# The convolution of the next token tile issued between the groups of the current tile's matmul

**Profile.** How to read it: one execution, slowest core, us unless ns; L and a number is a source line. 1 busy time by engine, 2 the same in 40 slices (tenths; PEclk the granted TensorE clock), 3 DMA queues, 4 the chain that set the end, 5 groups by cost and what they waited for, 6 DMA issues and landing times.

```text
span 1944.7 us, 17458 instructions; the slowest of 8 cores (1915.1 to 1944.7 us)
## 1 busy us (share of the span) xinstructions
PE 1376.7 (71%) x6280; PEld 615.8 (32%) x6372; DVE 464.8 (24%) x985; ACT 221.4 (11%) x514; POOL 58.8 (3%) x83
## 2 busy tenths in 40 slices
PE   0043548039959597468999967799999487999970
PEld 0012534012323233232444424234444241444430
DVE  2332213023000000635200034531000535200025
ACT  0010005010000000250000004200000160000000
POOL 3000001000000000000000000000000000000000
PEclk9999998568979798787999987789999697999995
DMA  4000015940799996071634402444433061653404
GB/s 85 7 6 10 1 13 66 188 136 1 127 191 227 195 194 147 1 216 58 240 136 175 128 1 34 183 173 174 173 109 108 1 194 45 238 173 110 150 1 173
DMA packets 72938, 222.95 MB, mean 115 GB/s; under 512 B 10821, under 2 KB 60085, under 8 KB 68470
## 3 DMA queue, kind: packets, MB, share of 16 engines
q0 software_dynamic: 58544, 154.10, 33.3%
q1 hardware_dynamic: 14310, 67.73, 9.2%
HBM read 205.32 MB, written 67.43 MB: 140 GB/s over the span
## 4 chain that ended last, share of the span: by engine, by line
PE 57%; DMA 13%; DVE 12%; another core or an unknown queue 9%; issue 4%; ACT 3%; POOL 1%; DVEq 1%; SPq 0%; ACTq 0%; POOLq 0%
PE ps L954 38%; DMA wtb<-WT 6%; DVE bnbuf L105 5%; DMA uTb<-uT 3%; PE ps L912 2%; PE ps L958 2%; PE ps L914 2%; PE ps L961 1%; PE ps L794 1%; DMA o<-outf 1%; DVE r1b L105 1%; PE ps L796 1%; DVE nt L105 1%; PE ps L821 1%
## 5 line engine op out<-in xcount | busy, mean ns | idle before, releaser
L954 PE MATMUL ps<-wtb,r1b 128*128 128x512 bf16 x3884 | 892.0, 386 | 68.9 <-DVE wtb L105 62.8
L954 PEld LDWEIGHTS ps<-wtb,r1b 128*128 128x128 bf16 x3968 | 383.2, 99 | 571.1 <-issue 144.5
L105 DVE CAST scr<-ps 128x512 bf16<-128x512 f32 x64 | 44.2, 691 | 606.7 <-PE ps L961 603.3
L110 ACT CAST scr<-ps 128x512 bf16<-128x512 f32 x64 | 37.5, 586 | 980.8 <-PE ps L961 839.8
L827 PE MATMUL ps<-uTb,bandb 128*128 128x256 bf16 x128 | 38.0, 297 | 151.3 <-DVE r1b L105 151.3
L105 DVE BATCH_NORM_STATS2 bnbuf<-scr 128x6 f32<-128x512 bf16 x128 | 88.8, 694 | 13.4 <-ACT carry L110 0.5
L105 DVE TENSOR_TENSOR wtb<-wtb,eyeb 128x128 bf16<-128x128 bf16 x32 | 7.2, 225 | 324.2 <-DMA wtb<-WT 321.7
L105 DVE CAST r1b<-ps 128x256 bf16<-128x256 f32 x128 | 54.3, 425 | 115.6 <-PE ps L833 106.5
L105 DVE TENSOR_SCALAR outf<-scr,bnagg,sigcol 128x1024 f32<-128x1024 bf16 x64 | 52.0, 812 | 99.3 <-DMA o<-outf 97.3
L110 ACT CAST carry<-ps 128x256 bf16<-128x256 f32 x128 | 47.7, 373 | 239.6 <-PE ps L823 226.5
L821 PE MATMUL ps<-carry,pstat 128*128 128x256 bf16 x128 | 38.2, 298 | 43.4 <-DMA uTb<-uT 27.0
(11 more groups left out here) (534 smaller groups left out, 887.8 us busy)
## 6 DMA issues: line engine op xcount, KB each, us to landing
wtb<-wscr POOLq DMA_DIRECT2D x24, 4096.0 KB, 15.1
wtb<-WT POOLq DMA_DIRECT2D x8, 4096.0 KB, 51.7
wscr<-wtb SPq DMA_DIRECT2D x8, 4096.0 KB, 17.9
o<-outf SPq DMA_DIRECT2D x64, 512.0 KB, 2.7
uTb<-uT POOLq DMA_DIRECT2D x16, 1024.0 KB, 14.5
g<-cvb_re POOLq DMA_DIRECT2D x1, 1024.0 KB, 7.5
g<-cvb_im POOLq DMA_DIRECT2D x1, 1024.0 KB, 11.5
catb<-CatA POOLq DMA_DIRECT2D x1, 288.0 KB, 7.8
```

The source lines that it names most:

```text
L105: t = sy.inc("V", fn(*a, **kw))
L110: t = sy.inc("S", fn(*a, **kw))
L954: T.matmul(ps[bi][0:128, 0:512], r1b[:, it * TT + tb * 128: it * TT + (tb + 1) * 128], wtb[par][:, it * 512:(it + 1) * 512], start=(it == ...
```

**Timings so far.**

- time, median of 2 runs: 1946.67 us (1945.79 to 1947.55)
- profiled execution, its own time: 1945.78 us
- its span on the slowest core (others 1915.1 to 1937.1): 1944.7 us
- TensorE matmuls busy: 1376.7 us (71%)
- VectorE busy: 464.8 us (24%)
- ScalarE busy: 221.4 us (11%)
- VectorE statistics of the second layer norm, 128 pieces: 88.8 us
- convolution's evictions on VectorE (128x256, x128): 54.3 us
- stores of the output, x64, 512 KB each, landing after: 2.7 us median

**Task.**

```python
# S4: a convolution along the 4096 channels, its kernel K from the DPLR parameters
y = irfft(rfft(u, n=2*L) * rfft(K, n=2*L), n=2*L)[..., :L] + D[0] * u
x = layernorm(u + y)
# FFN with LoRA experts, mixed by gates (E = 4, R = 8)
base  = einsum('bsi,oi->bso', x, W) + b                  # 4096 x 4096
gates = softmax(einsum('bsi,ei->bse', x, Wr))
proj  = einsum('bsi,eri->bser', x, A)
mix   = einsum('bse,bseo->bso', gates * 2.0, einsum('bser,eor->bseo', proj, Bm))
out   = layernorm(x + base + mix)
```

**Modification.** The convolution becomes a generator, `conv_gen`. Within the big matmul of tile t a step of tile t+1's convolution is issued after every second group. It writes to a second copy of the activations (`r1x`), works on 512 columns at a time instead of two halves of 256, has its evictions and squares on ScalarE alone, and sums channels with f32 additions on VectorE (`accS`, `accQ`) in place of matmuls with a column of ones. To make room in on-chip memory, the output pieces go from 1024 to 512 columns, the normalisation's from 2048 to 1024, and the LoRA matrix is loaded slice by slice. The big matmul keeps banks 5 to 7 (three), the convolution has banks 0 to 4. Tile 0's first two weight loads are issued ahead of its convolution instead of after step 11.

```diff
+        def conv_gen(t, war):
+            rb = r1x[t % 2]
+            sy.waits("V", [bank_r.get("accT")] + war)
+            vch(V.memset, accS[:, :], 0.0)
+            vch(V.memset, accQ[:, :], 0.0)
+            sy.waits("T", t_ssm + [bank_r.get("carrynxt0")])
+            for c in range(16):
...
+                T.matmul(ps[4][0:128, 0:512], pstat[:, :], carry[cur][:, :], start=True, stop=False)
+                T.matmul(ps[4][0:128, 0:512], win_sb[:, 0:128], uTb[:, slA], start=False, stop=False)
+                cmt = sy.inc("T", T.matmul(ps[4][0:128, 0:512], win_sb[:, 128:256], uTb[:, slB], start=False, stop=True))
...
+                T.matmul(ps[biA][0:128, 0:512], band0b[:, :], uTb[:, slA], start=True, stop=False)
+                amt = sy.inc("T", T.matmul(ps[biA][0:128, 0:512], wout_sb[:, 0:128], carry[cur][:, :], start=False, stop=True))
...
+                T.matmul(ps[biB][0:128, 0:512], band1b[:, :], uTb[:, slA], start=True, stop=False)
+                T.matmul(ps[biB][0:128, 0:512], band0b[:, :], uTb[:, slB], start=False, stop=False)
+                bmt = sy.inc("T", T.matmul(ps[biB][0:128, 0:512], wout_sb[:, 128:256], carry[cur][:, :], start=False, stop=True))
...
+                cv = sch(S.copy, carry[nxt][:, :], ps[4][0:128, 0:512])
...
+                evA = sch(S.copy, rb[:, rsA], ps[biA][0:128, 0:512])
+                sqA = sch(S.square, uTb[:, slA], rb[:, rsA])
...
+                evB = sch(S.copy, rb[:, rsB], ps[biB][0:128, 0:512])
+                sqB = sch(S.square, uTb[:, slB], rb[:, rsB])
...
+                sy.waits("V", [evA, evB])
+                vch(V.tensor_add, accS[:, :], accS[:, :], rb[:, rsA])
+                vch(V.tensor_add, accS[:, :], accS[:, :], rb[:, rsB])
+                sy.waits("V", [sqA, sqB])
+                vch(V.tensor_add, accQ[:, :], accQ[:, :], uTb[:, slA])
+                vch(V.tensor_add, accQ[:, :], accQ[:, :], uTb[:, slB])
+                if c == 4:
+                    uq_tok[2] = u_dma(t, 2, [sy.tok("T"), sy.tok("S"), sy.tok("V")])
+                if c == 8:
+                    uq_tok[3] = u_dma(t, 3, [sy.tok("T"), sy.tok("S"), sy.tok("V")])
+                yield
...
         def ln2_norm(pend, t_sc):
...
-                for hf in range(4):
+                for hf in range(8):
                     op = outf[hf % 2]
                     sy.waits("V", [bank_w.get(("outf", hf % 2))])
...
+                scr_tb[tb] = t_of
...
+            if t == 0:
+                w_dma(0, 0)
+                w_dma(0, 1)
+                bmt_dma(0)
+                bmt_dma(1)
+                conv_state[0] = conv_gen(0, [sy.tok("YB")])
+            while conv_state[0] is not None:
+                conv_pump()
...
-                    bi = (os * 4 + tb) % 8
+                    gidx = os * 4 + tb
+                    bi = 5 + gidx % 3
...
                     if (os + tb) % 2 == 0:
-                        sy.waits("V", [bank_w[bi], bank_r.get("scr16")])
+                        sy.waits("V", [bank_w[bi], scr_tb.get(tb)])
                         ev = vch(V.tensor_copy, dst, ps[bi][0:128, 0:512])
                     else:
-                        sy.waits("S", [bank_w[bi], bank_r.get("scr16")])
+                        sy.waits("S", [bank_w[bi], scr_tb.get(tb)])
                         ev = sch(S.copy, dst, ps[bi][0:128, 0:512])
                     bank_r[bi] = ev
+                    if t + 1 < ntile:
+                        if gidx == 1:
+                            conv_state[0] = conv_gen(t + 1, [sy.tok("T"), sy.tok("S"), sy.tok("V")])
+                        if gidx % 2 == 1:
+                            conv_pump()
+                        if gidx == 31:
+                            conv_pump()
```

More of the change, by code:

```diff
@@ L112, in sch @@
             return t
-        for k in ["GS", "GP", "GG", "GU0", "GU1", "GW0", "GW1", "GH0", "GH1",
+        for k in ["GS", "GP", "GG", "GB0", "GB1", "GU0", "GU1", "GW0", "GW1", "GH0", "GH1",
                   "YB", "YS0", "YS1", "YO0", "YO1", "YW0", "YW1"]:
@@ L131, in build_nc @@
         opdcol = sb("opdcol", [128, 1], F32)
-        ztile = sb("ztile", [1, 128], F32)
+        accS = sb("accS", [128, TT], F32)
+        accQ = sb("accQ", [128, TT], F32)
+        ztile = accS[0:1, 0:128]
         Vstack = sb("Vstack", [64, 8], F32)
         tc = sb("tc", [64, 2], F32)
-        vct_re = sb("vct_re", [64, 64], F32); vct_im = sb("vct_im", [64, 64], F32)
-        ccre = sb("ccre", [128, 32], F32); ccim = sb("ccim", [128, 32], F32)
-        ft = sb("ft", [64, 448], F32)
         biasrb2 = sb("biasrb2", [1, D4], BF16)
         onesrb = sb("onesrb", [1, 128], BF16)
+        win_sb = sb("win_sb", [128, 256], BF16)
+        wout_sb = sb("wout_sb", [128, 256], BF16)
+        pstat = sb("pstat", [128, 128], BF16)
+        band0b = sb("band0b", [128, 128], BF16)
+        band1b = sb("band1b", [128, 128], BF16)
+        carry = [sb(f"carry{i}", [128, TT], BF16) for i in range(2)]
+        _scms = [nc.sbuf_tensor("vct_re", [64, 64], F32), nc.sbuf_tensor("vct_im", [64, 64], F32),
+                 nc.sbuf_tensor("ccre", [128, 32], F32), nc.sbuf_tensor("ccim", [128, 32], F32),
+                 nc.sbuf_tensor("ft", [64, 448], F32), nc.sbuf_tensor("jj", [128, 128], F32),
+                 nc.sbuf_tensor("hank0", [128, 128], F32), nc.sbuf_tensor("hank1", [128, 128], F32)]
+        vct_re, vct_im, ccre, ccim, ft, jj, hank0_, hank1_ = [cm.__enter__() for cm in _scms]
+        hankb = [hank0_, hank1_]
         for i, n in enumerate(["lam_re", "lam_im", "p_re", "p_im", "q_re",
@@ L209, in build_nc @@
         t_vstack = sy.tok("V")
[L211 to L219, removed]
         sy.waits("G", [sy.tok("V"), sy.tok("S")])
@@ L401, in kpath @@
                 sy.wait("S", bm)
-                t_band0 = sch(S.copy, bandb0[:, :], ps[4][0:128, 0:128])
+                t_band0 = sch(S.copy, band0b[:, :], ps[4][0:128, 0:128])
                 sy.waits("T", [hg1])
@@ L405, in kpath @@
                 sy.wait("S", bm1)
-                t_band0 = sch(S.copy, bandb1[:, :], ps[5][0:128, 0:128])
+                t_band0 = sch(S.copy, band1b[:, :], ps[5][0:128, 0:128])
                 yield
@@ L677, in build_nc @@
         t_ssm = [t_band0, t_wo, t_ps, t_zc, sy.tok("V"), sy.tok("S")]
-        r1b = sb("r1b", [128, NCH * TT], BF16)
+        for _cm in reversed(_scms):
+            _cm.__exit__(None, None, None)
+        r1x = [sb(f"r1x{i}", [128, NCH * TT], BF16) for i in range(2)]
         scr16 = sb("scr16", [128, NCH * TT], BF16)
         wtb = [sb(f"wtb{i}", [128, NCH * 512], BF16) for i in range(2)]
-        outf = [sb(f"outf{i}", [128, 1024], F32) for i in range(2)]
+        outf = [sb(f"outf{i}", [128, 512], F32) for i in range(2)]
         catb = sb("catb", [128, NCH * 36], BF16)
-        bmtb = sb("bmtb", [32, D4], BF16)
+        bmt2 = sb("bmt2", [32, 1024], BF16)
         eyeb = sb("eyeb", [128, 128], BF16)
@@ L697, in build_nc @@
         sigcol4 = sb("sigcol4", [128, 4], F32)
[L698 to L699 removed]
+        nt = sb("nt", [128, 1024], BF16)
+        ntf = sb("ntf", [128, 512], F32)
         projf = ntf[0:32, 0:TT]
[L701 removed]
+        m_row = outf[0][0:1, 0:TT]
+        ginv2 = m_row[0:1, 0:TT]
+        geexp = outf[1][0:4, 0:TT]
         gates4 = geexp
@@ L722, in build_nc @@
         ln2_pend = None
+        scr_tb = {}
+        bmt_tok = {}
+        bmt_war = {}
+        conv_state = [None, None, None, None, None, None, None]
+        def conv_gen(t, war):
[5 more added lines that the diff above has]
+            for c in range(16):
+                cur, nxt = c % 2, (c + 1) % 2
+                biA, biB = c % 2, 2 + c % 2
+                slA = slice(((2 * c) % 16) * TT, ((2 * c) % 16 + 1) * TT)
+                slB = slice(((2 * c + 1) % 16) * TT, ((2 * c + 1) % 16 + 1) * TT)
+                rsA = slice((2 * c) * TT, (2 * c + 1) * TT)
+                rsB = slice((2 * c + 1) * TT, (2 * c + 2) * TT)
+                sy.waits("T", [uq_tok[c // 4]])
+                sy.waits("T", [bank_r.get("psC"), bank_r.get(4)])
+                T.matmul(ps[4][0:128, 0:512], pstat[:, :], carry[cur][:, :], start=True, stop=False)
+                T.matmul(ps[4][0:128, 0:512], win_sb[:, 0:128], uTb[:, slA], start=False, stop=False)
+                cmt = sy.inc("T", T.matmul(ps[4][0:128, 0:512], win_sb[:, 128:256], uTb[:, slB], start=False, stop=True))
+                bank_w["psC"] = cmt
+                sy.waits("T", [bank_r.get(biA)])
+                T.matmul(ps[biA][0:128, 0:512], band0b[:, :], uTb[:, slA], start=True, stop=False)
+                amt = sy.inc("T", T.matmul(ps[biA][0:128, 0:512], wout_sb[:, 0:128], carry[cur][:, :], start=False, stop=True))
+                bank_w[biA] = amt
+                sy.waits("T", [bank_r.get(biB)])
+                T.matmul(ps[biB][0:128, 0:512], band1b[:, :], uTb[:, slA], start=True, stop=False)
+                T.matmul(ps[biB][0:128, 0:512], band0b[:, :], uTb[:, slB], start=False, stop=False)
```

(130 more changed lines are left out.)

139 lines of the change are left out of this document (13 added, 126 removed).

**Outcome.** Run time went up by 3.5%.

| | before | after |
|---|---|---|
| time, median | 1945.72 us (10 runs) | 2014.93 us (11 runs) |
| ratio after to before, 95% interval | | 1.0352 (1.032 to 1.0383) |
| span of the slowest core, profiled | 1944.7 us | 2006.0 us |
| TensorE matmuls busy | 1376.7 us | 1318.3 us |
| VectorE busy | 464.8 us | 581.9 us |

The change made the kernel slower by 3.5%; TensorE has less to do and still the span is 61 us longer. (One run of each kernel, 2090.35 and 2152.75 us, fell in a second, slower state of the chip; the ratio leaves them out.)

A forecast was written before the change was run, and what follows sets the result against it. It took TensorE as the bound in tiles 1 and 2 and weight loads in tile 0. Sum: 1946 - 180 + 56 + 75 + 14 + 20 + 12 + 15 = 1958 us, range 1885 to 2010.

The forecast's parts named there:

- Removing three convolution stages: Tiles 1 to 3: three stages of 60 us, in which TensorE mostly waits, leave the path; about -180 us.
- The stall behind the output norm: Big matmul, three tiles: TensorE stalls some 25 us each until VectorE's copy frees the first of three banks; +75 us.
- The convolution's matmuls: Tiles 1 and 2, where TensorE is the bound: 16 interleaved steps add 28 us a tile; +56 us.
- Tile 0's phase: Tile 0's big matmul: two more quarters of uT load there, their issue waiting on VectorE behind the loads; +20 us.
- The tail and the first convolution: After the last tile the end grows by 14 us; at the start, two weight loads ahead of tile 0's convolution add 12.
- Smaller pieces in normalisation and the drain: Smaller normalisation pieces and draining the accumulations were to add 15 us.
- The fast side: Half-size stores land nearly twice as fast, stalls shrink to 10 us each, tile 0 hides its additions; about 1885 us.

**Why the prediction was wrong.**

The prediction said 1958 us, no clear change, with a range of 1885 to 2010; measured were 2014.93 us and a ratio of 1.0352 (1.032 to 1.0383).

**The main cause of the outcome.** The interleaving works, and the room for it was bought too dearly: the output is stored in half-width pieces, which make VectorE's output norm 45 us long instead of 31 to 33 us, and the big matmul has three accumulator banks, whose first one is freed only behind that norm. So TensorE stands still for 27 to 29 us in three tiles and the tail is 16 us longer. With 1024-wide pieces put back (and the bias row cut to 512 columns to make room), the changed kernel fell from a ratio of 1.0352 to 1.0076: 54 of the 69 us lost. With three banks alone put into the kernel before, it took 3.2% more. With the interleaving alone taken out of the changed kernel, it took about 123 us more. With the narrow pieces and the three banks kept, but the first evictions of tiles 1 to 3 and all of tile 0 moved from VectorE to ScalarE, and one weight load held back until the norm was through, the ratio was 1.001, and the stalls of tiles 1 to 3 fell to 4.5 to 7 us.

**Removing three convolution stages, put at -180 us: right.** Measured were -175 us.

**The stall behind the output norm, put at 25 us in three tiles: right in mechanism.** It was 27 to 29 us. The norm was put at 43 to 46 us and took 45.1. Less the 16 to 18 us in which TensorE has groups, that gives 25 to 30 us, and the sum took the lower end. The price in the phase is some 31 us a tile, not 25: that is how much longer tile 3's phase was, which has no convolution in it. Part of it is TensorE's clock, which goes between two levels, 1.2 and 2.4 GHz (0.50 and 1.00 of full speed below). After a pause in tile 1 a group of 32 matmuls took 9.47 us where one without a pause took 7.07. The granted clock was 0.73 in the 45 us of that norm and 0.95 over the whole phase; in the kernel before it was 0.95 and 0.99 in the same stretches:

```profile
918.60:963.80 45.20, 18.66 (x77) 7.48 (x77) 17.49 (x33) 3.60 (x6) 0.00 (x0) 0.73 0.47 179
1959.40:2006.00 46.60, 0.00 (x0) 0.00 (x0) 17.47 (x32) 0.00 (x0) 0.00 (x0) 0.50 0.48 180
```

```profile
910.80:954.90 44.10, 43.88 (x186) 18.16 (x191) 12.99 (x17) 0.12 (x1) 0.89 (x1) 0.95 0.69 265
1913.80:1944.60 30.80, 0.00 (x0) 0.00 (x0) 13.00 (x16) 0.00 (x0) 0.00 (x0) 0.50 0.68 273
```

(Stretches of VectorE's output norm in tile 1 and in the tail, the changed kernel first: length, busy us of TensorE, its weight loads, VectorE, ScalarE, GpSimd, clock, DMA share, GB/s.) TensorE was busy 43.9 of 44.1 us during the norm before, and 18.7 of 45.2 us after. In the tail, where it does nothing, the clock stood at 0.50 in both kernels. The second row of each pair shows the stores by themselves: 180 GB/s in half-width pieces, 273 in full ones.

**The convolution's matmuls, put at 28 us in each of tiles 1 and 2: right for these tiles, forgotten in tile 0.** Without the interleaving the phases of tiles 0, 1 and 2 were 30, 27 and 28 us shorter. The prediction charged tile 0 nothing for these matmuls, as that tile waits for weights. But the weights have two buffers, so a load of a slice starts only when TensorE has finished with the slice two before it. What is added to TensorE's work then pushes the loads back too, and doesn't fall into the wait. Counted from the start of the phase, the loads of slices 4 and 6 were issued after 92 and 177 us in the kernel before, after 126 and 225 us in the changed one, and after 115 and 204 us in the changed one without the interleaving. A load itself took less time than before, 43.8 instead of 51.7 us.

**Tile 0's phase, put at +20 us for two more loads of uT: this step failed.** It grew by 47.5 us. The term left out the convolution's matmuls and the three banks, and its premise was off as well: GpSimd's timeline shows one more load of uT in the phase, three instead of two (before first, then after). That their issue waits behind VectorE was right, but it held nothing up in this trace: the weight load behind each of them still waited 7.5 to 8.0 us for TensorE.

```profile
644.97 0.88 POOL L119 DMA_DIRECT2D uTb<-uT  x1
699.51 0.88 POOL L119 DMA_DIRECT2D uTb<-uT  x1
```

```profile
600.47 0.91 POOL L119 DMA_DIRECT2D uTb<-uT  x1 [51.32 <-DVE accQ L105]
609.09 1.68 POOL L119 DMA_DIRECT2D wtb<-WT  x1 [7.71 <-PE ps L756]
...
699.40 0.91 POOL L119 DMA_DIRECT2D uTb<-uT  x1 [54.52 <-DVE accQ L105]
...
797.30 0.92 POOL L119 DMA_DIRECT2D uTb<-uT  x1 [53.40 <-DVE accQ L105]
```

Taking the interleaving out, and with it both the convolution's matmuls and all three loads, made the phase 30 us shorter. Three banks put into the kernel before made it 14 us longer, since VectorE waits for a weight slice ahead of its copies, and eight banks had hidden that. Together they are 44 of the 47.5 us. Over all eight cores the phase took 309.5 to 315.9 us before, 345.1 to 361.6 after, 321.2 to 335.7 without the interleaving and 319.5 to 329.1 with three banks alone, so neither effect is the spread between cores. How the 30 us split between matmuls and loads stays open, as no run took out one of them alone.

**The tail and the first convolution, put at +14 and +12 us: right,** with 15.8 and 15.3 us. For the second the stretch up to the first row operation stands, which took 410.8 to 423.1 us on the eight cores before and 425.5 to 440.7 after. Smaller pieces in normalisation and the drain were put at 15; outside the phases it was 5.

The sum was 12 above the time before, where 61 was measured between the two profiles: tile 0 lacked 28 us (47.5 against 20) and the stalls 19 (three times 31 against 75), and the other terms nearly cancel. Both large misses were costs put too low: tile 0 was charged for one addition of three, and a stall at the low end of its own range and without the slower clock behind it.

**The fast side, stores that land nearly twice as fast: didn't happen.** Median us from issue to landing, before and after:

```profile
DMA to landing us min/median/max: 2.6/2.7/15.9
```

```profile
DMA to landing us min/median/max: 2.0/2.1/3.3
```

Half the bytes took 0.6 us less of 2.7. The line through the two points has a part of 1.5 us that doesn't shrink with the size. With the 1024-wide pieces put back into the changed kernel the median was 3.0 us, which makes this part 1.2 us. The Trainium skill, in "DMA: Bandwidth & Descriptors", section "Anatomy of one DMA — SWDGE (gpsimd) path", gives about 2.0 us plus the bytes over 436 GB/s for one DMA issued by GpSimd. The traces show a smaller fixed part, 1.2 to 1.5 us, for these stores, which SyncE issues. The slope they leave open: 256 KB in 0.6 us are 437 GB/s and agree with the page, 256 KB in the 0.9 us between 2.1 and 3.0 us are 291 GB/s. VectorE's piece went from 812 to 546 ns, likewise not by half.

**What to carry to other kernels.**

When a restructuring shrinks a buffer to make room, price the shrink at the place where the buffer's loop is exposed: halved pieces, whose store has 1.2 to 1.5 us that don't shrink, took the output norm from 31 to 45 us. A norm of 44 us cost TensorE no wait under eight banks; under three, one of 31 us cost a stall of 14 us a tile and one of 45 us a stall of 27 to 29. A reserve of accumulator banks is time: count how many groups TensorE can run before the one engine that frees the first bank gets to it, with everything that stands ahead in that engine's queue. Where a stage waits for loads into two buffers, work added to the engine that frees a buffer is not free: price it at its full length. And a stall that is removed starts the next load sooner, so look at what that load collides with before counting the gain.

**What the runs showed that was not expected.**

- A weight load of 4 MB that starts within the output norm holds a store up: by 13.91 us in tile 2 of the changed kernel when the first two slices' evictions were moved to ScalarE. The same wait stands in the kernel before, 14.19 us at 952.89 us and 14.76 us in tile 3, but only 5.50 us in tile 2, and cost nothing there. Holding the load back took the norm from 58 to 61 us to 46 to 49, and the longest landing of a store from 14.8 to 3.9 us.
- The kernel before had nearly the same norm length in tile 1 as the kernel after, 44.1 and 45.1 us, for different reasons: full-width pieces with the collision, and half-width pieces without it. With three banks alone the kernel before stalled, loaded its next slice later and had a norm of 30.7 us.
- Tile 0's phase took 361.6, 347.7 and 360.4 us on the slowest core of three kernels with the same code for it but for the length of a bias row, and 341.0 to 361.6 us over their 24 cores. An effect of under 14 us there can't be read from the slowest core of one profile each.
